# Key scales by halves on one bank, a third bank for other products, idle products moved, and a new order on every engine

## The chip, the cores and the metric

The kernel runs on 8 cores of one Trainium2 chip. Each core computes one half of the tokens of one of four batches, with the other half's tokens as keys of the first attention, and no core waits for another. The time is the device time in microseconds of the slowest core; a run gives one number, and the median of the runs counts. TensorE (PE) has a granted clock, shown as a share of 2.4 GHz; 0.50 is 1.2 GHz.

## The reference

A first attention with 16 heads of width 8 over 512 tokens and a modulation, then six layers of local attention (16 heads of width 64, window 32) and a feed-forward part:

```python
h = _layernorm(x) * (1 + ca) + sa
x = x + ga * _L0_attn_ref(h, ...)          # full softmax attention, 512 tokens
h = _layernorm(x) * (1 + cb) + sb
x = x + gb * _L0_ffn_ref(h, ...)
# _L0_ffn_ref, six times:
q = l2norm(q) * qs; k = l2norm(k) * ksc    # per head, width 64
q = q * cos * scale + rotate_half(q) * sin * scale
k = k * cos * inv + rotate_half(k) * sin * inv
x = local_attention(q, k, v) @ Wo + x      # window of 32 and the one before it, masked
x = (a * gelu(gate)) @ W2 + b2 + x         # after a layer norm
```

Tokens are shifted by one in half of the channels before both parts of a layer.

## The kernel before

Each core has 384 tokens as three chunks of 128 (f counts chunks over all layers, 0 to 17). The first part ("stage A") is 12 units u, one for each chunk and group of four heads: `maxima` (scores, for their maximum), `peaks` (a transposition), `exps` (scores again, less the maximum, then exp on ScalarE) and `weighted` (times the values). The second part ("stage B") has for each chunk the steps

- `heads` (queries and keys of one half, four for each chunk), `square_sums`, `norms`, `norm_parts` (POOL: one Newton step for the inverse norms, then the keys' norms split into parts), `norm_rows` (the parts turned into rows on TensorE, ScalarE copies them out), `scale` (a product that spreads the rows over the 128 rows of a key tile; VectorE multiplies it into kT),
- `values`, `scores` (the mask is added by a product first, then queries times keys), `weigh`, `prob_sums`, `blocks`, `move` and `fetch` (softmax, and the turn of the probabilities through memory), `apply` (times the values),
- `product`, `token_major`, `statistics`, `scaled`, `feature_major` (layer norm), `gate`, `up`, `down`.

Stage B's step names with half-chunk number n have two for each chunk. A chunk of layer i+1 needs the `down` of the same chunk in layer i.

Every engine runs its steps in one fixed order. The order comes from the tables PLACES_A and PLACES: each step has a number for each engine, and `order` sorts by it (`order_a` drops an idle step with a place of zero or less). Nothing but this sorting is planned; the waits follow from semaphores.

Banks of the product memory are handed out by `Ring` in the order of TensorE's steps: the next step on a ring takes the next bank and waits until the step that had it was drained. `bank_n` (banks 2 and 5) serves square_sums, norms, norm_rows and both halves of scale; `bank_b` (6 and 7) serves values, apply, product, token_major, feature_major, gate, up, down and write_out. Banks 0 and 1 are for heads, 3 and 4 for scores.

An idle product multiplies a tile of zeros and nothing reads it. There are four ahead of everything, 15 steps `idle` in stage A, and inside a unit's `peaks` as many as IDLE_A lists, with these columns.

## Time and profile before

| | us |
|---|---|
| runs shown | 465.22, 467.73, 467.98; median 467.73 |
| the profiled execution | 474.56 |
| its span, slowest core (0) | 472.7 |
| span of the fastest core (1) | 456.3 |
| PE busy | 406.8 (86%) |
| VectorE (DVE) busy | 309.1 (65%) |
| POOL busy | 257.6 (55%) |
| ScalarE (ACT) busy | 229.2 (48%) |

Busy shares are means over a start, six layers and an end with different limits. PE is matrix products, PEld the loading of their fixed operand. All durations below are of the profiled execution, and most of its core 0; a name as `psum<-kT,qT` is what an instruction writes and reads, and a product of float32 appears as two records. L numbers are lines of the kernel before.

### The profile page before, as it was taken

The numbers are of one execution on the slowest core, as the hardware profiler recorded it, in microseconds if no ns is written. First come the engines' busy times: TensorE is split into PE (matmuls) and PEld (weight loads), VectorE is DVE, ScalarE is ACT, GpSimd is POOL, SyncE is SP. The second block draws the span as 40 slices with busy tenths as digits, with TensorE's granted clock in tenths as the row PEclk, the third lists the DMA queues.
The fourth block names the chain that finished last, engine by engine and source line by source line (L and its number), as shares of the span: only waits on it lengthen the run. The fifth ranks groups of instructions, "written<-read, shape, count | busy, mean of one in ns | idle before, by whom it ended". The sixth has DMA issues, their size and how long they took to land. (4 is left out here: it accounts for less than half of the span.)

```text
span 472.7 us, 15233 instructions; the slowest of 8 cores (456.3 to 472.7 us)
## 1 busy us (share of the span) xinstructions
PE 406.8 (86%) x6358; PEld 307.8 (65%) x6358; DVE 309.1 (65%) x666; ACT 229.2 (48%) x462; POOL 257.6 (55%) x358
## 2 busy tenths in 40 slices
PE   7999999867788898988989799897998879898674
PEld 3344566646665787667875688766886668766563
DVE  2233378624788568866788657885688766787632
ACT  1122355545463566545765357654566446653421
POOL 2000001005998369873798637985479844989300
PEclk9655699978999999999999899998999999999986
DMA  7890000002246426645555445664457634545400
GB/s 190 254 281 1 1 3 2 1 1 73 107 148 202 135 91 223 201 152 166 192 218 195 145 152 179 228 210 135 135 181 267 205 113 143 188 151 182 147 24 17
DMA packets 43504, 66.62 MB, mean 141 GB/s; under 512 B 4590, under 2 KB 22892, under 8 KB 42668
## 3 DMA queue, kind: packets, MB, share of 16 engines
q1 hardware_dynamic: 42860, 64.63, 42.1%
q10 hardware_dynamic: 576, 1.02, 0.8%
q8 instruction: 50, 0.82, 0.7%
q14 instruction: 18, 0.15, 0.1%
HBM read 28.48 MB, written 9.63 MB: 81 GB/s over the span
## 5 line engine op out<-in xcount | busy, mean ns | idle before, releaser
L958 DVE SCALAR_TENSOR_TENSOR turned<-psum,small,tabs 128x512 f32<-128x512 f32 x108 | 75.7, 738 | 16.4 <-ACT turned L1172 16.2
L690 PE MATMUL psum<-r_in,wqkv 128*128 128x128 f32 x576 | 77.2, 284 | 3.8 <-DVE r_in L1046 2.8
L690 PEld LDWEIGHTS psum<-r_in,wqkv 128*128 128x128 f32 x576 | 70.3, 195 | 10.2 <-DVE r_in L1046 3.8
L1286 POOL TENSOR_TENSOR turned<-turned,tabs 128x512 f32<-128x512 f32 x36 | 45.9, 1276 | 15.3 <-ACT turned L1172 15.3
L1256 POOL TENSOR_TENSOR rstd_a<-var_a,halves_a 128x1 f32<-128x1 f32 x3 | 1.6, 549 | 93.2 <-DVE var_a L939 93.2
L766 PE MATMUL psum<-pxT,v 128*64 128x64 f32 x1152 | 44.0, 233 | 9.4 <-issue 4.4
L766 PEld LDWEIGHTS psum<-pxT,v 128*64 128x64 f32 x1152 | 39.3, 145 | 18.6 <-issue 7.4
L1301 POOL TENSOR_TENSOR qT<-turned,swapped 128x512 f32<-128x512 f32 x36 | 46.8, 1299 | 6.8 <-DMA swapped<-turned 6.0
L1171 ACT ACTIVATE sq<-psum 128x512 f32<-128x512 f32 x36 | 21.5, 597 | 54.1 <-PE psum L690 54.0
L1301 POOL TENSOR_TENSOR keys_raw<-turned,swapped 128x512 f32<-128x512 f32 x36 | 45.7, 1270 | 0.0
L1338 POOL TENSOR_TENSOR px<-px,rd 128x512 f32<-128x512 f32 x36 | 37.7, 1048 | 11.7 <-DVE rd L991 10.8
L904 DVE TENSOR_REDUCE peaks<-psum 128x1 f32<-128x512 f32 x48 | 31.0, 684 | 17.4 <-PE psum L618 15.7
L1333 POOL TENSOR_TENSOR sdiff<-sdiff,rqs 128x512 f32<-128x512 f32 x36 | 37.5, 1042 | 8.7 <-DVE sdiff L985 8.7
L1209 ACT COPY v<-psum 128x512 f32<-128x512 f32 x36 | 21.0, 585 | 36.6 <-DMA v<-v 36.6
L699 PE MATMUL psum<-wqkv,r_in 128*128 128x512 f32 x72 | 38.7, 619 | 0.0
L1126 ACT ACTIVATE pT<-psum 128x512 f32<-128x512 f32 x48 | 26.1, 595 | 22.4 <-PE psum L635 22.4
L792 PE MATMUL psum<-hn,w 128*128 128x128 f32 (+1 forms) x216 | 33.2, 300 | 4.4 <-ACT onT L1215 3.8
L776 PE MATMUL psum<-onT,wo 128*128 128x128 f32 x288 | 36.3, 279 | 0.2
L551 PE MATMUL psum<-idle 128*128 128x384 f32 (+2 forms) x58 | 34.5, 719 | 1.4 <-DVE idle L812 1.3
L751 PE MATMUL psum<-kT,qT 64*32 64x64 f32 x2304 | 31.0, 224 | 4.9 <-DVE kT L975 4.8
L1344 POOL TENSOR_TENSOR rstd<-var,mhalf 128x1 f32<-128x1 f32 x18 | 9.9, 552 | 45.4 <-DVE var L1019 45.4
L776 PEld LDWEIGHTS psum<-onT,wo 128*128 128x128 f32 x288 | 33.5, 192 | 1.4 <-ACT hid L1229 0.3
(153 smaller groups left out, 775.8 us busy)
## 6 DMA issues: line engine op xcount, KB each, us to landing
swapped<-turned SPq DMA_DIRECT2D x72, 256.0 KB, 2.6
wqkv<-in_wqkv SPq DMA_DIRECT2D x6, 1536.0 KB, 8.3
scratch<-pt SPq DMA_DIRECT2D x36, 256.0 KB, 2.5
pxT<-scratch SPq DMA_DIRECT2D x72, 128.0 KB, 2.8
v<-v SPq DMA_DIRECT2D x36, 192.0 KB, 2.5
wo<-in_wo SPq DMA_DIRECT2D x6, 512.0 KB
w<-in_w SPq DMA_DIRECT2D x6, 341.0 KB
v<-v SPq DMA_DIRECT2D x24, 64.0 KB, 2.5
```

Of the source, the lines that this page charges most:

```text
L551: engine.matmul(into[:, 0:n], idle[:, 0:P], idle[:, 0:n], start=True, stop=True)
L690: m = engine.matmul(bank(h % 2)[:, m_ * P:(m_ + 1) * P], wqkv[:, i % 2, which, c0:c0 + P], shifted(r_in, t), start=True, stop=True)
L699: engine.matmul(bk, shifted(r_in, t), wqkv[:, i % 2, 2, half * HU * DH:(half + 1) * HU * DH], start=True, stop=True).then_inc(fills, 1)
L751: m = engine.matmul(score_banks[WIN * w_:WIN * (w_ + 1), hp, j * 2 * WIN:(j + 1) * 2 * WIN], qT[rows, f % 2, m_, t0:t0 + WIN], kT[rows, i ...
L766: m = engine.matmul(bk[64 * hp:64 * hp + 64, (2 * j + s_) * 64:(2 * j + s_) * 64 + 64], v_, pxT[:, n % 2, s_, :, MU * hp + j, :], start=Tr ...
L776: m = engine.matmul(bk[:, 0:P], wo[:, i % 2, j, :], onT[:, j // MU, j % MU, :], start=j == 0, stop=j == HP - 1)
L792: m = engine.matmul(bk[0:n, c * P:(c + 1) * P], w1[:, f // ST % 2, c0:c0 + n], hn[:, :], start=True, stop=True)
L958: engine.scalar_tensor_tensor(out=turned[:, h % NROT, part, :, :], in0=x_, scalar=vec(("ks" if which else "qs", i)), in1=tab, op0=ALU.mult ...
L1286: engine.tensor_tensor(part, part, cos, ALU.mult).then_inc(s_cosines, 1)
L1301: engine.tensor_tensor(into, turned[:, h % NROT, 0, :, :], swapped[:, h % NSWAP, :, :], ALU.add).then_inc(s_rot, 1)
L1333: engine.tensor_tensor(sdiff[:, n % 2, :, :], sdiff[:, n % 2, :, :], r_, ALU.mult).then_inc(s_weigh, 1)
L1338: engine.tensor_tensor(px[:, n % 2, :, :, :], px[:, n % 2, :, :, :], r_, ALU.mult).then_inc(s_pn, 1)
```

## The change

- `scale` becomes two steps, one for each half, each of four products. All steps of the norms share bank 2; bank 5 joins the ring of the other products, which has three banks now.
- POOL splits a key's inverse norm into three bfloat16 parts in place of two float32 ones (two more operations for each chunk), and the rows, their transposition and the products of scale are bfloat16.
- The mask is added by two products over half of the rows each (64 of 128), with a selector in place of the identity; the mask constants are twice as long.
- All places are new. None of the 15 `idle` steps has a place above zero, so none is left; IDLE_A has more columns. For the last two chunks of the last layer IDLE_END lists idle products ahead of token_major, feature_major, up, down and write_out, on the bank that the step itself then takes.

```diff
-IDLE_A = ((), (128,), (384,), (), (256,), (256,), (384, 384,), (384,), (), (256,), (384, 384,), ())
+IDLE_A = ((256,), (384, 384,), (), (384,), (384, 384,), (384,), (384, 384,), (384, 384,), (256,), (384,), (384, 256,), (256,))
+END_KINDS = ("product", "token_major", "feature_major", "gate", "up", "down", "write_out")
+IDLE_END = ((), (), (), (128,), (384, 384,), (384, 384,), (), (), (), (128,), (), (128,), (), (256,))
...
-    "norm_rows": dict(tensor=((10.075,), (24.422,), (37.011,),), scalar=((17.802,), (32.242,), (40.464,),)),
+    "norm_rows": dict(tensor=((9.131,), (24.486,), (40.412,),), scalar=((11.595,), (19.627,), (31.59,),)),
...
-    bank_b = ring("b", (6, 7))
-    bank_n = ring("n", (2, 5))
+    bank_b = ring("b", (5, 6, 7))
+    bank_n = ring("n", (2,))
...
+        def idle_late(into, reps):
+
+            engine.matmul(into[:, 0:reps * P].rearrange("p (a q) -> p a q", a=reps), ident,
+                          ident.rearrange("p (a q) -> p a q", a=1).broadcast_to([P, reps, P]), start=True, stop=True)
...
                     pe.wait_ge(*ring_.free(*step))
+                    if kind in END_KINDS and step[1] >= NCH - 2:
+                        for cols in IDLE_END[END_KINDS.index(kind) * 2 + step[1] - (NCH - 2)]:
+                            idle_late(bk, cols // P)
...
-                f, = k
+                n, = k
+                f, half = divmod(n, 2)
+                rows = slice(SC * half, SC * (half + 1))
                 pe.wait_ge(s_selr, 1)
-                for half in range(2):
-                    pe.wait_ge(*bank_n.free("scale", 2 * f + half))
                 pe.wait_ge(*bank_n.empty("norm_rows", f))
-                for m_, half in itertools.product(range(MU), range(2)):
-                    rows = slice(SC * half, SC * (half + 1))
-                    m = engine.matmul(bank_n.bank("scale", 2 * f + half)[:, m_ * P:(m_ + 1) * P], selr[rows, m_, :],
-                                      rnT[rows, f % 2, :], start=True, stop=True)
-                    if m_ == MU - 1:
-                        m.then_inc(bank_n.filled, 1)
+                for m_ in range(MU):
+                    m = engine.matmul(bk[:, m_ * P:(m_ + 1) * P], selr[rows, m_, :], rnT[rows, f % 2, :], start=True, stop=True)
+                m.then_inc(fills, 1)
...
-                mask = masks_b[:, 1 if t == 0 else 0, :].rearrange("p (k j) -> p k j", k=1).broadcast_to([P, MU, 2 * WIN])
+                windows = masks_b[:, 2:4, :].rearrange("p v j -> p (v j)")
                 for hp in range(2):
-                    engine.matmul(score_banks[:, hp, :].rearrange("p (k j) -> p k j", k=MU), ident_b[:, :], mask, start=True,
-                                  stop=False, skip_group_check=True)
+                    rows = slice(DH * hp, DH * (hp + 1))
+                    mask = masks_b[rows, 1 if t == 0 else 0, :].rearrange("p (k j) -> p k j", k=1)
+                    engine.matmul(score_banks[:, hp, :].rearrange("p (k j) -> p k j", k=MU), windows[rows, :],
+                                  mask.broadcast_to([DH, MU, 2 * WIN]), start=True, stop=False, skip_group_check=True)
...
-                engine.tensor_copy(r_hi.bitcast(F32R), r_k).then_inc(s_newton, 1)
+                engine.tensor_copy(r_hi, r_k).then_inc(s_newton, 1)
                 pool.wait_ge(s_newton, done + 5)
-                engine.tensor_tensor(r_lo, r_k, r_hi, ALU.subtract).then_inc(s_parts, 1)
+                engine.tensor_tensor(left, r_k, r_hi, ALU.subtract).then_inc(s_newton, 1)
+                pool.wait_ge(s_newton, done + 6)
+                engine.tensor_copy(r_mid_, left).then_inc(s_newton, 1)
+                pool.wait_ge(s_newton, done + 7)
+                engine.tensor_tensor(r_lo, left, r_mid_, ALU.subtract).then_inc(s_parts, 1)
```

Three places on TensorE show the new order. The lines of the changed program are some 10 higher. First the start, from the products on hT to the first `pack` (`selg`); L593 and L603 are `rope`, L584 and L594 make ct, L597 and L607 the values, L576 and L586 the gates. Before:

```order
L576 MATMUL psum<-sig,wmod 128x1 x4
L593 MATMUL psum<-hT,wa 128x512
L584 MATMUL psum<-hT,small 128x512
L593 MATMUL psum<-ct,wa 128x512
L593 MATMUL psum<-hT,wa 128x512
L593 MATMUL psum<-ct,wa 128x384
L551 MATMUL psum<-idle 128x384
L597 MATMUL psum<-wa,ct 128x128 x4
L593 MATMUL psum<-ct,wa 128x384
L551 MATMUL psum<-idle 128x384 x2
```

and now:

```order
L603 MATMUL psum<-hT,wa 128x512 x2
L594 MATMUL psum<-hT,small 128x512
L607 MATMUL psum<-wa,ct 128x128 x4
L603 MATMUL psum<-ct,wa 128x512
L603 MATMUL psum<-ct,wa 128x384
L586 MATMUL psum<-sig,wmod 128x1 x4
L603 MATMUL psum<-ct,wa 128x384 x2
```

The idle products are gone, both products on hT stand ahead of the one that makes ct, and the gates stand behind it. Second, the middle of a layer, from the transposition of the rows of the second chunk (L717, now L728) to the norms of the third (L713, now L723); L690 and L700 are heads, L742 and L753 masks, L751 and L762 scores, L727 and L738 scale. Before:

```order
L717 MATMUL psum<-small,rn 64x128
L727 MATMUL psum<-rnT,selr 128x128 x8
L699 MATMUL psum<-wqkv,r_in 128x512
L690 MATMUL psum<-r_in,wqkv 128x128 x4
L742 MATMUL psum<-masks_b,ident_b 128x256 x2
L751 MATMUL psum<-kT,qT 32x64 x32
L690 MATMUL psum<-r_in,wqkv 128x128 x4
L699 MATMUL psum<-wqkv,r_in 128x512
L707 MATMUL psum<-sq,pairsel 32x128 x16
L713 MATMUL psum<-small,nsq 128x128
```

and now:

```order
L728 MATMUL psum<-ident_b,rn 64x128
L700 MATMUL psum<-r_in,wqkv 128x128 x4
L738 MATMUL psum<-rnT,selr 128x128 x4
L753 MATMUL psum<-masks_b 128x256 x2
L762 MATMUL psum<-kT,qT 32x64 x32
L738 MATMUL psum<-rnT,selr 128x128 x4
L700 MATMUL psum<-r_in,wqkv 128x128 x4
L717 MATMUL psum<-sq,pairsel 32x128 x16
L723 MATMUL psum<-small,nsq 128x128
```

Heads moved between the transposition and the first scale, the scores stand between the two scales, and both values (L699) moved out behind, so the square sums follow heads. Third, the same layer a little earlier, from the gate of the last chunk of the layer before (L792, now L803) to its down (L798, now L809). Before:

```order
L792 MATMUL psum<-hn,w 128x128 x2
L792 MATMUL psum<-hn,w 85x128
L792 MATMUL psum<-hn,w 128x128 x2
L792 MATMUL psum<-hn,w 85x128
L713 MATMUL psum<-small,nsq 128x128
L798 MATMUL psum<-hid,w 128x128 x3
```

and now:

```order
L803 MATMUL psum<-hn,w 128x128 x2
L803 MATMUL psum<-hn,w 85x128
L803 MATMUL psum<-hn,w 128x128 x2
L803 MATMUL psum<-hn,w 85x128
L738 MATMUL psum<-rnT,selr 128x128 x4
L700 MATMUL psum<-r_in,wqkv 128x128 x4
L809 MATMUL psum<-hid,w 128x128 x3
```

A scale and a product of heads stand where one transposition stood.

## Rows read from the trace of the kernel before

**Rows 1.** Spans and mean granted clock by core.
```profile
core 0: 472.7 us, clock 0.927
...
core 1: 456.3 us, clock 0.965
```

**Rows 2.** Stretches of core 0: length, busy (count) of PE, PEld, DVE, ACT, POOL; PEclk, DMA.
```profile
16.00:38.00 22.00, 21.22 (x42) 8.03 (x41) 6.86 (x16) 4.14 (x7) 0.00 (x0) 0.50 0.83 252
...
38.00:53.00 15.00, 15.00 (x49) 7.57 (x50) 6.93 (x12) 4.18 (x8) 0.00 (x0) 0.50 0.01 2
```

**Rows 3.** Stretches of core 1, same columns.
```profile
12.00:16.00 4.00, 3.35 (x4) 0.79 (x3) 0.75 (x1) 0.61 (x1) 0.00 (x0) 0.60 0.99 321
...
16.00:28.40 12.40, 11.49 (x38) 4.63 (x39) 6.78 (x16) 3.32 (x7) 0.00 (x0) 1.00 0.97 296
...
28.40:53.00 24.60, 22.65 (x268) 14.53 (x268) 16.63 (x31) 12.15 (x23) 0.00 (x0) 1.00 0.17 50
```

**Rows 4.** PE in order of time, core 0, start: start, us, what, [idle before].
```profile
26.67 2.93 PE L551 MATMUL psum<-idle 128*128 128x384 f32 x4
...
37.93 0.79 PE L618 MATMUL psum<-k,q 32*128 32x512 f32 x2
...
51.24 2.93 PE L551 MATMUL psum<-idle 128*128 128x384 f32 x4
```

**Rows 5.** PE in order of time, core 1, start.
```profile
28.40 0.50 PE L618 MATMUL psum<-k,q 32*128 32x512 f32 x2
```

**Rows 6.** Stretches of core 0: one layer, and part of one.
```profile
184.50:241.40 56.90, 50.36 (x932) 41.21 (x930) 42.73 (x91) 32.03 (x65) 41.48 (x56) 1.00 0.56 185
...
232.00:256.00 24.00, 21.50 (x455) 16.15 (x453) 21.14 (x39) 13.93 (x32) 22.02 (x32) 1.00 0.64 224
```

**Rows 7.** PE in order of time, core 0, inside layers.
```profile
207.69 0.96 PE L751 MATMUL psum<-kT,qT 64*32 64x64 f32 x64 [1.39 <-DVE kT L975]
...
213.97 0.93 PE L792 MATMUL psum<-hn,w 128*128 128x128 f32 x6 [1.21 <-ACT onT L1215]
...
223.24 1.06 PE L690 MATMUL psum<-r_in,wqkv 128*128 128x128 f32 x8
...
235.37 0.38 PE L742 MATMUL psum<-masks_b,ident_b 128*128 128x256 bf16 x2
...
237.48 1.59 PE L792 MATMUL psum<-hn,w 128*128 128x128 f32 x12
...
240.36 0.91 PE L798 MATMUL psum<-hid,w 128*128 128x128 f32 x6 [1.18 <-DVE hid L1032]
...
244.86 0.66 PE L727 MATMUL psum<-rnT,selr 32*128 32x128 f32 x8 [0.49 <-ACT rnT L1192]
...
251.91 0.30 PE L713 MATMUL psum<-small,nsq 128*128 128x128 f32 x1 [0.48 <-ACT nsq L1179]
...
255.44 0.30 PE L717 MATMUL psum<-small,rn 128*64 128x128 f32 x1
```

**Rows 8.** POOL in order of time, core 0, inside a layer.
```profile
254.89 0.20 POOL L1324 CAST rn<-rn_k 128x16 fp32r<-128x16 f32 x1
...
255.17 0.22 POOL L1326 TENSOR_TENSOR rn<-rn_k,rn 128x16 f32<-128x16 f32 x1
...
255.35 1.04 POOL L1333 TENSOR_TENSOR sdiff<-sdiff,rqs 128x512 f32<-128x512 f32 x1
```

**Rows 9.** PE in order of time, core 0, the end.
```profile
449.73 0.30 PE L785 MATMUL psum<-small,xn 128*128 128x128 f32 x1 [2.53 <-DVE xn L1026]
...
461.05 0.33 PE L785 MATMUL psum<-small,xn 128*128 128x128 f32 x1 [1.94 <-DVE xn L1026]
...
461.93 2.93 PE L792 MATMUL psum<-hn,w 128*128 128x128 f32 x12 [0.55 <-ACT hn L1221]
```

**Rows 10.** Groups of instructions: busy us, mean ns | idle before, releaser.
```profile
L690 PEld LDWEIGHTS psum<-r_in,wqkv 128*128 128x128 f32 x576 | 70.3, 195 | 10.2 <-DVE r_in L1046 3.8 <-DVE turned L958 3.4 <-issue 1.2
...
L742 PEld LDWEIGHTS psum<-masks_b,ident_b 128*128 128x128 bf16 x72 | 7.1, 105 | 0.8
```

More of the change, by code:

```diff
@@ new lines @@
+    "idle": dict(tensor=(-10.762, -1.845, -0.208, -2.769, -64.539, -61.955, -3.462, -3.941, -16.286, -3.388, -2.742,
+            -0.797, -0.848, -6.571, -13.313, -3.933, -7.729, -10.404, -14.25,)),
+    "silu": dict(vector=-62.021),
+    "mod": dict(scalar=-70.239, tensor=-54.403, vector=-11.829),
+    "gates": dict(tensor=2.076, vector=0.985),
+    "norm": dict(vector=-29.735, gpsimd=-27.913),
+    "normed": dict(vector=-10.158),
+    "hT": dict(tensor=-24.188, scalar=-28.872),
+    "ct": dict(tensor=-5.153, scalar=-11.264),
@@ L158 @@
+    "tokens": dict(scalar=(45.718, 48.272, 47.698,)),
+    "normed2": dict(vector=(48.967, 64.992, 55.534,)),
+    "rT": dict(tensor=(52.545, 48.182, 49.695,), scalar=(50.172, 53.315, 47.733,)),
 }
@@ L208 @@
 TAIL = 0
[L209 removed]
+LOADS = (30.098, 72.073, 3.913)
 PLACES = {
[L211 to L249 removed]
@@ new lines @@
+    "weigh": dict(gpsimd=((41.097, 33.042,), (46.791, 57.678,), (62.758, 66.271,),)),
+    "prob_sums": dict(vector=((30.084, 27.612,), (39.36, 39.462,), (52.475, 54.943,),),
+        gpsimd=((38.716, 42.983,), (62.055, 62.049,), (67.409, 66.897,),)),
+    "blocks": dict(vector=((34.83, 28.342,), (39.6, 43.796,), (55.021, 56.593,),)),
+    "move": dict(sync=((50.566, 63.175,), (61.855, 44.331,), (74.976, 75.242,),)),
+    "fetch": dict(sync=((54.773, 49.884,), (66.446, 65.178,), (76.595, 76.712,),)),
@@ L470, in build @@
             bank_b.fill(*step)
-        if step[0] in ("square_sums", "norms", "norm_rows"):
+        if step[0] in ("square_sums", "norms", "norm_rows", "scale"):
             bank_n.fill(*step)
-        if step[0] == "scale":
-            for half in range(2):
-                bank_n.fill("scale", 2 * step[1] + half)
     for step in plan["scalar"]:
@@ L559, in tensor @@
             for ring_ in (bank_a, bank_m, bank_b, bank_n):
-                if step in ring_.turn and kind not in ("maxima", "scale"):
+                if step in ring_.turn and kind != "maxima":
                     bk, fills = ring_.bank(*step), ring_.fills(*step)
@@ L1473, in constants @@
     selr = np.zeros((2 * SC, MU, P), f)
-    for h, part, m, hp in itertools.product(range(2), range(2), range(MU), range(2)):
+    for h, part, m, hp in itertools.product(range(2), range(3), range(MU), range(2)):
         selr[SC * h + 2 * MU * part + 2 * m + hp, m, 64 * hp:64 * hp + 64] = 1
@@ L1478, in constants @@
     ok = (j >= q) & (j <= q + WIN)
-    masks = np.zeros((P, 2, 2 * WIN), f)
-    masks[:] = np.where(np.tile(ok, (4, 1)), 0.0, NEG)[:, None, :]
-    masks[0:WIN, 1, 0:WIN] = NEG
+    masks = np.zeros((2, 2, WIN, 4, 2 * WIN), f)
+    masks[:, :, :, 0:2] = np.where(ok, 0.0, NEG)[None, None, :, None, :]
+    masks[:, 0, :, 1, 0:WIN] = NEG
+    q = np.arange(WIN)
+    for w in range(4):
+        masks[:, min(w, 1), q, 2 + w // 2, w % 2 * WIN + q] = 1
+    masks = masks.reshape(P, 4, 2 * WIN)
     c["masks"] = masks
```

154 lines of the change are left out of this document (70 added, 84 removed), and 13 rows, old and new, of tables (scalar, vector).

## Prediction

> **What bounds the kernel now.** I read the spans of the cores first [rows 1]. The slowest core sets the time: core 0 took 472.7 us where core 1, with the same program, took 456.3. The reader is to see that 16.4 us of the profiled execution are no property of the instruction stream. The stretches say where they went: from 16 to 53 us core 0 had a granted clock of 0.50 (1.2 of 2.4 GHz) with TensorE busy for 21.22 us of 22 and 15.00 of 15 [rows 2], while core 1 had 1.00 from 16 us on [rows 3]. So the first maxima of the first attention begin at 37.93 us on core 0 [rows 4] and at 28.40 on core 1 [rows 5]. At the low level TensorE is the bound of the start, and a part of what it runs there is idle products: the pair at 26.67 alone took 2.93 us [rows 4].
>
> Then the layers. One takes 56.9 us with TensorE busy for 50.36 and POOL for 41.48 [rows 6]. Neither is full, but in 232 to 256 us POOL is busy for 22.02 of 24, so there the two alternate as the bound. TensorE's waits that the change can touch are of 0.5 to 1.4 us [rows 7]. Last the end: the work runs through one chunk at a time, TensorE waits 2.53 and 1.94 us for the normed tokens, and the twelve passes of gate and up that take 1.59 us in a layer [rows 7] take 2.93 there [rows 9].
>
> **The start.** All 15 idle steps go; the four products ahead of everything stay. On core 0 six of them lie between the input's arrival and the first maxima. The pair of rows 4 gives 1.46 us for each, so 8.8 us come off a stretch in which TensorE hardly waits; 37.93 becomes 29 to 30. It cannot be much earlier, since core 1 at full clock came there at 28.40 and waits for VectorE in between (11.49 busy of 12.4, [rows 3]). After that point nothing is saved: the places inside the units go from 3200 columns in IDLE_A and six steps of 384 (5504 in all) to 5632.
> What I can't read is the clock. On core 0 it came back just after a pair of idle products at 51.24 us [rows 4]. In the new order the second unit has such a pair, the next stands in the fifth, and the order ahead of them now starts with three full-height products in a row (two on hT, then the one that makes ct), where before one of them stood behind others. I take it that the clock is back by the second unit: the slowest core gains about 9 us. If it came back only in the fifth, three more units would run at the low level. Core 1 does between five and six units in the 22.65 us of products of 28.4 to 53 us [rows 3], about 4.1 each, and the first maxima take 0.79 us for 0.50 [rows 4, 5]: 2.4 us more for each unit, up to 4 where all scales with the clock, 7 to 12 in all, and the gain would be nil. If the early row of full products brings it back before the packs, the gain reaches 14. A core like core 1 may lose some microseconds; that costs nothing as long as it stays below the slowest. **Start: -9 us (-14 to 0).**
>
> The Trainium skill (TensorE: Matmul & The Clock Gate, "What's actually happening") has it that the half rate is the default and that activity releases it; by that rule taking away early products is a risk for every core, not a gain for the one at the low level. Rows 2 and 4 agree with it in part: TensorE was busy all the time at the low level and still was not let up until the pair at 51.24.
>
> **The layers.** Gains for one layer: the wait for hid at 240.36 (1.18) goes, as a product of heads (1.06 for eight passes, at 223.24) and a scale now stand between up and down; the wait of scale for its rows (0.49, and one like it in the third chunk) goes, with heads or an apply put between; the wait of up for a free bank (1.21, released by the copy of onT) shrinks by about 0.8 with three banks, since the product behind it needs the same copy; the mask pairs, 0.38 each, can run on two halves of the rows at once, worth 0 to 0.19 (the half of 0.38), 0.1 taken, times six. Sum -3.5 (1.18 + 0.9 + 0.8 + 0.6) [rows 7].
> Losses for one layer: norms now follows the square sums of the second chunk directly, 0.48 as in the place that has this already (251.91); scores follows scale in the second chunk, so the multiplication into kT lies open, 0.6 (0 if VectorE has slack, 1.4 as in the wait at 207.69); the square sums of the third chunk directly follow heads, so ScalarE's squaring lies open, 0.7, somewhat more than the 0.48 of a shorter copy; the rows of the third chunk's scales (255.44, no wait now) have one group of products less ahead of them, about as long as the 1.06 of heads, and POOL's two more operations come in front: 0.28 and 0.18 from start to start [rows 8], 0.46 for each chunk. That makes 1.1 to 1.5 there. The scales: eight products in 0.66 become two groups of four bfloat16 ones, between 0.33 and 0.6 each; I take 0.45, so +0.24 times three. Sum +3.6 to +4.0, which cancels the gains.
> I don't take the sum as it is. The losses stand in the stretch where POOL leads, ahead of two waits that can swallow TensorE's delay (1.39 at 207.69, and the bank's). Half a microsecond for each layer is left as a gain, -3 us in six. Ends: all of the losses and the upper price for kT and POOL, +1.5 each; gains alone with half of the losses swallowed, -2 each. **Layers: -3 us (-12 to +9).**
>
> The Trainium skill (TensorE: Matmul & The Clock Gate, Part 3, "The mechanism") lets a weight load overlap a product in flight only where the row groups differ; the old scale alternated two groups, the new one stays on one, and by that rule its groups of four would not overlap. The trace is against it: the products of heads stay on all rows, each has a load of 195 ns [rows 10], and eight still take 1.06 us [rows 7].
>
> At nothing I put: the bfloat16 transposition of the rows (same size, one instruction); masks with twice the columns, loaded with the constants before any scores; POOL's fills for the next layer, now ahead of its first cosines, where they wait for an apply, but the rotation behind waits for a transfer anyway; the fetch behind a second move on SP's queue. Were their covers gone, they are inside the +1.5.
>
> **The end.** Two pairs of idle products ahead of the last transpositions of normed tokens, and four single ones, fill the waits of 2.53 and 1.94 us [rows 9]. At full clock a pair takes about 1.5 us and fits; gate and up then fall from 2.93 to 1.59, in the last two chunks, -2.7 at most, and a small rest is lost in the singles. If the level is low when they begin, a pair takes 2.93 and sticks out by 0.4 and 1.0. **End: -2.5 us (-3.5 to +1.5).**
>
> Sum against the profiled execution's own 474.56 us: -9 -3 -2.5 = -14.5, so **460 us**. The median of the runs shown is 467.73, 6.8 below that execution: in those runs the slowest core must have lost less of the start, so against them only about 2 of the 9 us count, and 460 is 1.6% below the median. Differences under 1% I take for no change.
>
> **Rivals.** *The clock stays down until the fifth unit.* Same bound as before with less to do; start 0, the rest as forecast: 474.6 - 5.5 = 469. For it: single idle products did not bring it back on core 0 for 35 us. Against: core 1 came back after a mean of 0.60 in 12 to 16 us, with no idle product between [rows 3].
> *POOL and the single bank.* The rows of the third chunk's scales come later by POOL's two operations in each of three chunks and by POOL's order, TensorE stands at them, and since all four steps of the norms share one bank, nothing of the next chunk can pass. It decides from about 2 us more for each layer than is swallowed; at the upper end, +1.8 times six, 474.6 - 11.5 + 11 = 474, slower than the runs before. For it: 22.02 of 24. Against: POOL waits elsewhere, 41.48 of 56.9.
> *The waits really go.* -2 in each layer: 474.6 - 11.5 - 12 = 451.
> *Loads don't overlap on one row group.* The scales take 4 x (105 ns of a bfloat16 load, [rows 10], plus 82 ns, an eighth of 0.66) = 0.75 each, +0.84 in 18 chunks, 15 us on the path: about 474.6 - 14.5 + 15 = 475. It is what the rule of the Trainium skill named above would do here.
>
> **How the numbers follow.** Forecast 0.50, clock late 0.20, POOL and bank 0.12, waits gone 0.14, loads 0.04. The forecast's own spread (its start term alone covers 5 us) puts a fifth of it above 463. Faster by over 1% (below 463.1): 0.40 + 0.14 = 0.54; slower by over 1% (above 472.4): 0.12 + 0.04, less what of these ends below it, 0.14; the rest 0.32. The range from 450 to 472 takes in the clock case and the edge of the waits case and leaves out the two that come later. Forecast alone: 455 to 465.
>
> **What would show it.** Right: first maxima near 30 us on the slowest core, spans of the cores within some 10 us of each other, gate and up of the last chunk under 2 us, no wait at down of the third chunk, layers of 56 to 57. Wrong: a granted clock of 0.50 beyond 45 us on several cores, or over 2 us of waiting ahead of the transposition of rows in the third chunk, or layers over 58.

## The result and the profile after

The changed kernel is slower: 485.28 us (median of four runs, 484.19 to 488.86) beside 467.86 for the kernel before (465.22 to 471.12), a ratio of 1.036, 95% interval 1.028 to 1.044. Its profiled execution took 486.0 us. The prediction was 460, within 450 to 472: wrong in size and in sign. The medians and ranges here hold all timed runs of a kernel, and the ratios leave out runs in which a whole die was slow or that lie over 1.5% above the fastest of the same kernel.

The spans of the cores come first again. Before, two of the eight were slow, core 0 of [rows 1] and core 2 with 472.6 us; now all eight take over 474 us:

```profile
core 0: 484.2 us, clock 0.919
...
core 4: 474.2 us, clock 0.942
```

The fastest core now takes 474.2 us where core 1 took 456.3 before. The stretches of [rows 3] and [rows 2], core 1 first, then core 0:

```profile
12.00:16.00 4.00, 3.99 (x6) 1.20 (x4) 0.76 (x2) 0.00 (x0) 0.00 (x0) 0.64 1.05 335
16.00:28.40 12.40, 8.74 (x37) 5.59 (x38) 6.82 (x17) 4.51 (x8) 1.18 (x3) 0.73 0.97 303
28.40:53.00 24.60, 20.13 (x152) 12.71 (x152) 12.22 (x22) 7.96 (x15) 0.00 (x0) 0.58 0.13 40
...
16.00:38.00 22.00, 16.76 (x62) 9.52 (x61) 11.68 (x25) 6.42 (x12) 1.18 (x3) 0.66 0.81 247
38.00:53.00 15.00, 12.08 (x93) 7.78 (x92) 7.84 (x14) 6.05 (x12) 0.00 (x0) 0.61 0.00 1
```

On core 1 the granted clock from 28.4 to 53 us is 0.58 where it was 1.00, and 152 records of products stand there where 268 did. Core 0 has a higher clock than before in these two stretches, and gets its first maxima as early as forecast, but not what comes behind them [rows 4]:

```profile
29.20 0.79 PE L628 MATMUL psum<-k,q 32*128 32x512 f32 x2
...
37.65 2.93 PE L553 MATMUL psum<-idle 128*128 128x384 f32 x4
```

The second row is the pair of idle products of the second unit. Behind it the clock came back, on core 0 at 40.6 us and on the others between 38.8 and 44.3; on all eight it fell again between 42.2 and 51.1 us, for 7 to 10 us.

Inside a layer TensorE has new waits in place of the old ones [rows 6, 7]:

```profile
193.40:250.95 57.55, 51.16 (x944) 40.80 (x949) 42.74 (x91) 32.21 (x64) 43.07 (x63) 1.00 0.55 182
```

```profile
244.01 0.28 PE L753 MATMUL psum<-masks_b 64*128 64x256 bf16 x2
...
246.54 0.39 PE L738 MATMUL psum<-rnT,selr 32*128 32x128 bf16 x4
...
247.86 0.88 PE L809 MATMUL psum<-hid,w 128*128 128x128 f32 x6
...
250.36 0.33 PE L723 MATMUL psum<-small,nsq 128*128 128x128 f32 x1 [0.38 <-ACT nsq L1190]
...
257.50 0.85 PE L762 MATMUL psum<-kT,qT 64*32 64x64 f32 x64 [0.90 <-POOL qT L1312]
260.54 1.08 PE L717 MATMUL psum<-sq,pairsel 128*32 128x128 f32 x32 [0.78 <-DVE kT L986]
...
265.75 0.22 PE L728 MATMUL psum<-ident_b,rn 128*64 128x128 bf16 x1 [1.37 <-POOL rn L1343]
...
277.63 0.30 PE L796 MATMUL psum<-small,xn 128*128 128x128 f32 x1 [0.86 <-DVE xn L1037]
```

Down (L809) starts without a wait, the mask pair takes 0.28 for 0.38 us, a half's scale 0.39. The row at 257.50 is a wait for the queries that POOL turns, the one at 260.54 a wait for the shared bank: the square sums read nothing of kT, but take bank 2 when VectorE has read the scale out of it. The row at 265.75 is the wait for the rows of the third chunk, which had none at 255.44 before. POOL's part of it, the four operations on rn that stand for the two of [rows 8], 0.28 us from start to start:

```profile
239.85 0.20 POOL L1337 CAST rn<-rn_k 128x16 bf16<-128x16 f32 x1
240.13 0.22 POOL L1339 TENSOR_TENSOR rn_left<-rn_k,rn 128x16 f32<-128x16 f32 x1
240.41 0.20 POOL L1341 CAST rn<-rn_left 128x16 bf16<-128x16 f32 x1
240.69 0.22 POOL L1343 TENSOR_TENSOR rn<-rn_left,rn 128x16 bf16<-128x16 f32 x1
```

The end answers to [rows 9]: shorter waits for the normed tokens, and gate and up at full clock.

```profile
464.17 0.33 PE L796 MATMUL psum<-small,xn 128*128 128x128 f32 x1 [1.15 <-DVE xn L1037]
465.51 1.59 PE L803 MATMUL psum<-hn,w 128*128 128x128 f32 x12
...
474.04 0.33 PE L796 MATMUL psum<-small,xn 128*128 128x128 f32 x1 [0.65 <-DVE xn L1037]
```

One table carries the rest. It is worked out from the traces, mean of the eight cores, in us: the end of the first attention (ScalarE's last copy into r_in there, smallest and largest core behind it), the low clock (0.50) up to there, the first layer, the mean of layers two to five, and the last layer with what follows it (borders are VectorE's last write of r_in for a layer). The kernels are those of the experiments below.

| kernel | first attention ends | low clock | layer 1 | layers 2-5 | last + end |
|---|---|---|---|---|---|
| before | 100.5 (94-112) | 25 | 73.8 | 57.4 | 58.5 |
| after | 110.7 (107-115) | 44 | 77.8 | 58.4 | 56.4 |
| e1 start of before | 96.8 (94-107) | 12 | 78.0 | 58.7 | 57.0 |
| e2 idle steps back | 117.8 (116-120) | 38 | 77.8 | 58.9 | 57.2 |
| e3 before, no idle steps | 107.5 (106-109) | 59 | 74.4 | 57.5 | 58.8 |
| e4 before, start of after | 110.2 (108-113) | 44 | 74.9 | 57.7 | 58.5 |
| e5 orders of before | 101.8 (94-108) | 28 | 89.7 | 65.2 | 63.5 |
| e6 two operations fewer | 110.3 (109-113) | 42 | 74.8 | 58.0 | 56.3 |
| e7 two banks each | 110.5 (107-115) | 43 | 80.2 | 61.4 | 60.7 |
| e8 no idle in units | 115.0 (110-119) | 82 | 77.4 | 58.6 | 57.2 |
| e9 e3, units' idle of after | 106.0 (103-108) | 44 | 74.6 | 57.7 | 58.8 |
| e10 before, idle at the end | 97.0 (92-105) | 16 | 73.8 | 57.4 | 55.5 |
| e11 e1 and e6 | 95.7 (93-99) | 11 | 75.1 | 58.0 | 57.4 |
| e12 before, single bank | 95.8 (93-102) | 15 | 87.7 | 65.9 | 63.6 |
| e13 e9, early steps of after | 105.4 (103-107) | 44 | 74.8 | 57.9 | 58.2 |
| e14 after, whole masks | 110.6 (109-114) | 43 | 77.6 | 59.0 | 56.4 |
| e15 before, POOL as after | 98.7 (94-106) | 21 | 77.1 | 58.2 | 58.3 |
| e16 waits filled | 95.9 (93-103) | 15 | 74.0 | 57.3 | 55.4 |
| e17 e16, six ahead | 97.5 (94-101) | 16 | 75.3 | 58.1 | 56.1 |
| e18 e16, half masks | 97.1 (93-107) | 17 | 74.6 | 57.5 | 55.8 |

From before to after the mean core loses 16.1 us of span: +10.2 in the first attention, +4.0 in the first layer, +3.9 in layers two to five (four times 0.98), -2.1 at the end.

Layers of the same instructions in the same order differ from trace to trace: in the order of before the first takes 73.8 to 75.3 and layers two to five 57.3 to 58.1 (eight traces: before, e3, e4, e9, e10, e13, e16, e17), in the new order 77.4 to 78.0 and 58.4 to 58.9 (four: after, e1, e2, e8). A difference of a few tenths between two traces shows nothing by itself.

A part of what the layers lose is the clock, and in the first layer that is most of it. Core 0's first layer before, then after:

```profile
111.80:185.30 73.50, 62.67 (x1185) 50.60 (x1183) 52.42 (x108) 41.23 (x83) 57.08 (x78) 1.00 0.42 139
...
114.70:193.40 78.70, 66.22 (x1121) 52.03 (x1128) 52.09 (x104) 41.70 (x82) 58.36 (x84) 0.89 0.40 136
```

Mean of the cores, the clock was low for 1.0 us of the first layer before and for 13.9 after; 12.4 with the start of before (e1), 3.0 with the start of after in the kernel before (e4). So this low clock comes with the layers' part of the change. Cores that had it for 6.8 us of that layer take 75.6 and 76.2 us in the order of before (one each of e13 and e17) and 76.4 and 76.6 in the new one (e8, e1): at the same clock 0.6 us of the 4.0 is left, an estimate from four cores.

### The profile page after: what moved, and what is told of

Same layout as the page of the kernel before. It is cut to its first block and busy times, and to the rows that moved or that the text cites. A ratio compares the mean times of both kernels' runs of the same rounds, so it can differ in the third digit from the quotient of the medians.

```text
span 484.2 us, 15262 instructions; the slowest of 8 cores (474.2 to 484.2 us)
## 1 busy us (share of the span) xinstructions
PE 408.7 (84%) x6356; PEld 310.1 (64%) x6356; DVE 309.8 (64%) x666; ACT 232.7 (48%) x462; POOL 264.9 (55%) x394
## 5 line engine op out<-in xcount | busy, mean ns | idle before, releaser
L700 PE MATMUL psum<-r_in,wqkv 128*128 128x128 f32 x576 | 81.6, 289 | 4.1 <-DVE r_in L1057 2.8
L700 PEld LDWEIGHTS psum<-r_in,wqkv 128*128 128x128 f32 x576 | 71.4, 197 | 9.2 <-DVE r_in L1057 3.8
L1208 ACT ACTIVATE px<-sdiff 128x512 f32<-128x512 f32 x36 | 24.6, 682 | 55.4 <-POOL sdiff L1350 55.4
L777 PEld LDWEIGHTS psum<-pxT,v 128*64 128x64 f32 x1152 | 37.7, 142 | 11.0 <-issue 6.3
L777 PE MATMUL psum<-pxT,v 128*64 128x64 f32 x1152 | 42.1, 230 | 2.9 <-DMA pxT<-scratch 1.7
L709 PE MATMUL psum<-wqkv,r_in 128*128 128x512 f32 x72 | 40.0, 638 | 0.0
L762 PE MATMUL psum<-kT,qT 64*32 64x64 f32 x2304 | 31.6, 229 | 9.6 <-DVE kT L986 5.9
L762 PEld LDWEIGHTS psum<-kT,qT 64*32 64x32 f32 x2304 | 25.9, 107 | 14.7 <-issue 7.6
L993 DVE TENSOR_REDUCE smax<-psum 128x8 f32<-128x512 f32 x36 | 24.9, 691 | 15.4 <-PE psum L762 14.8
```

The costliest lines, as they stand in the source:

```text
L700: m = engine.matmul(bank(h % 2)[:, m_ * P:(m_ + 1) * P], wqkv[:, i % 2, which, c0:c0 + P], shifted(r_in, t), start=True, stop=True)
L709: engine.matmul(bk, shifted(r_in, t), wqkv[:, i % 2, 2, half * HU * DH:(half + 1) * HU * DH], start=True, stop=True).then_inc(fills, 1)
L762: m = engine.matmul(score_banks[WIN * w_:WIN * (w_ + 1), hp, j * 2 * WIN:(j + 1) * 2 * WIN], qT[rows, f % 2, m_, t0:t0 + WIN], kT[rows, i ...
L777: m = engine.matmul(bk[64 * hp:64 * hp + 64, (2 * j + s_) * 64:(2 * j + s_) * 64 + 64], v_, pxT[:, n % 2, s_, :, MU * hp + j, :], start=Tr ...
```

## The experiments

**The start: e1 to e4.** Theory: the idle steps held TensorE's clock, and without them it falls on every core. Rival: the new order of the first attention is slow by itself. e1 gives the changed kernel the start of before, e4 is its mirror:

```diff
-IDLE_A = ((256,), (384, 384,), (), (384,), (384, 384,), (384,), (384, 384,), (384, 384,), (256,), (384,), (384, 256,), (256,))
+IDLE_A = ((), (128,), (384,), (), (256,), (256,), (384, 384,), (384,), (), (256,), (384, 384,), ())
...
+    turn = iter([step for _, step in order_start(engine)])
```

> The changed kernel with the first attention (its idle steps, the table of its idle products and the order of all its steps on every engine) in the order of the kernel before; the layers and the end stay as changed. In the trace the changed kernel's core 0 left the first attention at 113.8 us and took 370.4 from there to the end of its span, the kernel before 110.9 and 361.8. If the start carries half of the loss and the layers the other half: the last transposition of the first attention at 94 to 97 us on most cores again, and 474 to 478 us. If all of the loss were in the layers: still 485. If all of it were in the start: 466 to 469.

Measured: 480.44 us (477.43 to 483.26), ratio 1.023 (1.006 to 1.039), a little above the 474 to 478 of half and half. The first attention ends at 96.8 on the mean core, but at 106.7 on the slowest; the layers stay as changed.

> The kernel before with the first attention of the changed kernel (its order on every engine, its idle products inside the units, no idle steps); the layers and the end stay as they were. Both theories of the start: the first attention ends at 104 to 114 on every core, 475 to 479. If the start costs nothing by itself and the loss is all in the layers: 466 to 469.

Measured: 481.03 (480.51 to 482.92), 1.025 (1.015 to 1.035), above the 475 to 479 expected; the end of its first attention, 110.2, is that of the changed kernel. So start and layers each carry a part. e3 takes only the idle steps from the kernel before:

```diff
-        if place > 0:
+        if place > 99:
             put(("idle", k), nth=(k,))
```

> The kernel before without its 15 idle steps (the products inside the units and the four ahead of everything stay); nothing else changes. Theory (clock): the granted clock is 0.50 for 17 to 35 us of the first 40 on every core, the first attention ends at 104 to 112, and the time goes from 468 to 474 to 479. Rival (order): the clock is as in the kernel before, the first maxima come earlier where the clock was low, and the time is 464 to 469.

Measured: 477.6 (475.01 to 482.81), 1.015 (1.004 to 1.026). Every core had the low clock for 55 to 65 us of the first attention and ended it at 106 to 109: the clock theory holds. e2 puts the steps back into the new order:

```diff
-        if place > 0:
+        if place > -99:
             put(("idle", k), nth=(k,))
```

> The changed kernel with the 15 idle steps of the kernel before put back ahead of the same step that followed them there; nothing else moves. Theory (clock): the early idle products kept TensorE at full clock on most cores, so with them the first attention ends at 94 to 97 us on most cores and the time is 474 to 478, as with the whole start of before. Rival (order): the new order of the first attention makes VectorE and ScalarE come late, and the low clock follows from the waits; then the first attention still ends at 105 to 113 on every core, and the added products cost 2 to 5 us: 485 to 489.

Measured: 495.6 (492.02 to 505.99), 1.054 (1.043 to 1.064), outside what either theory expected. The low clock shrank only from 44 to 38 us and the first attention ended 7 us later. The new order keeps a loss that the steps don't cure, and there they cost more than they bring; why so much more stays open.

**Idle products inside the units: e8 and e9.**

```diff
-IDLE_A = ((256,), (384, 384,), (), (384,), (384, 384,), (384,), (384, 384,), (384, 384,), (256,), (384,), (384, 256,), (256,))
+IDLE_A = ((),) * 12
```

> The changed kernel with no idle products inside the units of the first attention (5632 columns less); nothing else moves. In its trace these take 19.6 us of TensorE on core 1 from the first maxima on, some 10 of them at full clock in units five to ten, where TensorE is busy for 9.1 to 9.4 of 10 us. Theory (they lie on the path): the first attention ends 8 to 15 us earlier, at 95 to 101 us, whatever the clock. Rival (they hold the clock): the granted clock stays at 0.50 for 50 us or more and the first attention ends at 108 or later.

Measured: 492.28 (one run). My theory fell: without them the clock is low for 68 to 96 us and the end comes at 110 to 119. Core 1 of e8, in two stretches; TensorE has less to do and is slower:

```profile
28.40:53.00 24.60, 18.29 (x148) 12.40 (x146) 12.77 (x23) 8.66 (x17) 0.00 (x0) 0.50 0.15 45
...
53.00:110.00 57.00, 52.58 (x523) 38.67 (x523) 25.48 (x56) 23.43 (x47) 1.10 (x2) 0.56 0.01 2
```

e9 is e3 with the changed kernel's IDLE_A (5632 columns for 3200):

> The kernel before without its 15 idle steps, and with the idle products of the changed kernel inside the units (5632 columns for 3200); the order of all else is that of before. Measured so far: without the 15 steps and with 3200 columns the clock is low for 55 to 65 us of the first attention and its last transposition ends at 105 to 109; the changed kernel's start has 34 to 55 us of low clock and ends at 107 to 115. Theory (idle products in the early units bring the clock back, and the new order of the rest costs some 6 us by itself): low for 30 to 50 us, end at 98 to 103. Rival (the products inside the units cost what they bring): end at 105 to 112 here as well.

Measured: 478.41 (one run). Low for 38 to 51 us, as the theory had it, but end at 103 to 108: the rival's range holds six of the eight cores. The low clock is some 15 us shorter in all than in e3, and the end comes 1.5 us sooner.

**Which part of the order: e13.** With the units' idle products and no idle steps, the early steps alone stand in the changed order (the table is written shortly here):

```diff
+units = ("maxima", "peaks", "exps", "weighted", "outputs", "divide", "oT", "proj", "norm2", "tokens", "normed2", "rT")
+PLACES_A = {kind: (before if kind in units else after)[kind] for kind in after}
```

> The kernel before without its 15 idle steps and with the changed kernel's idle products inside the units; of the first attention, the steps up to the packs stand in the changed order, those of the units (maxima and all that follows) in the order of before. Measured: all in the order of before, the first attention ends at 106.0 us (mean of the eight cores); all in the changed order, 110.2. Theory (the units' order costs the 4 us): 105 to 107. Rival (the early order, which brings the packs later or the clock down sooner, costs them): 109 to 111.

Measured: 478.69 (one run), end at 105.4. All in the old order gives 106.0, all in the new one 110.2, at the same 44 us of low clock: the order of the units costs the 4 us. A part of it can be read from TensorE's rows. Before, core 1, maxima and the scores of another unit, on different rows (heads 0 and 1 of one unit, 2 and 3 of the other), start together:

```profile
56.27 0.50 PE L618 MATMUL psum<-k,q 32*128 32x512 f32 x2
56.28 0.66 PE L635 MATMUL psum<-q3m,k 32*128 32x128 f32 x8
```

After, core 1, a product over all rows of pT stands between them, both are of heads 0 and 1 and so on the same rows, and they run one after the other:

```profile
58.12 0.50 PE L628 MATMUL psum<-k,q 32*128 32x512 f32 x2
58.55 1.08 PE L660 MATMUL psum<-pT,vtok 128*32 128x128 f32 x32
59.56 0.66 PE L645 MATMUL psum<-q3m,k 32*128 32x128 f32 x8
```

Summed over the units, such pairs overlap for 7.5 us in e13 and 4.6 in e4 (mean of the cores). That this makes the 4 us is not shown: it was counted, not tried by itself. The Trainium skill (TensorE: Matmul & The Clock Gate, Part 3, "Packing small matmuls — row/col tiling") has it that small products on different tiles of the array can run at the same time; the rows of before agree, with starts 0.01 us apart.

**The layers: e5, e6, e7, e12, e15.** Theory: the new order's. Rival: POOL's two operations and the single bank.

```diff
-LOADS = (30.098, 72.073, 3.913)
+LOADS = (46.13, 99.812, 32.418)
...
-    "scale": dict(tensor=((14.225, 10.731,), (25.16, 25.834,), (43.972, 48.68,),),
+    "scale": dict(tensor=((11.959, 11.96,), (25.921, 25.922,), (39.246, 39.247,),),
...
```

> The instructions of the changed kernel (rows of the scales in three bfloat16 parts, one bank for the norms and three for the other products, masks on half of the array, idle products at the end) in the order of the kernel before, start and layers, with the two halves of a scale next to each other. By the traces, layers two to five take 57.4 us each in the kernel before (mean of the eight cores), 58.4 in the changed one and 58.7 with the start of before. Theory (order): the layers' loss is the new order's, so here they take 57.0 to 57.6, and with 2 us less in the last layer and the end the time is 0.99 to 1.00 of the kernel before. Rival (POOL and the single bank): the two operations more on POOL and the single bank carry it; here they take 58.2 to 59, or more, since nothing was moved to make room, and the ratio is 1.01 to 1.02.

Measured: 525.3 (521.04 to 533.04). Far beyond the rival too: 65.2 us a layer. e12 shows which part it was, in the kernel before:

```diff
-    bank_b = ring("b", (6, 7))
-    bank_n = ring("n", (2, 5))
+    bank_b = ring("b", (5, 6, 7))
+    bank_n = ring("n", (2,))
...
```

> The kernel before with the banks of the changed one: a single bank for the norms' four steps, three for the other products; the halves of a scale are made one after the other, the second when VectorE has read the first. The instructions of the changed kernel in this order took 65.4 us for a layer. Theory (the single bank does it): 63 to 66. Rival (POOL's two operations, where nothing was moved to make room for them): 57.5 to 60.

Measured: 516.6 (one run), 65.9 a layer. TensorE's waits on core 1: the second half's scale waits 18 times until VectorE has read the first, 29.3 us in all.

```profile
PE psum L727 <- DVE kT L975: 29.3, 18, 2.5
```

That is 4.9 of the 8.5 us that a layer takes more. The clock goes with it: in layers two to five it was low for 8.5 us of each, for 1.2 before (mean of the cores). So the single bank costs 8.5 us a layer, waits and clock together, where nothing makes room for it; in the new order layers with the same single bank take 58.4. e7 is the changed kernel with the two rings of before (the two ring lines above, the other way):

> The changed kernel with the banks of the kernel before: two for the norms' steps and scales, two for the other products. Theory (order): the layers stay within 0.3 us of 58.4. Rival (single bank): 57.4 to 57.9. If three banks for the products are worth what the prediction put on them (0.8 us for each layer), 59 to 59.5.

Measured: 503.64 and 534.86 (two runs, the trace is of the first), 61.4 a layer. The edit changes two things at once, a second bank for the norms and two for three of the other products, so 3 us a layer is the third bank's worth less what the second one brings, and the clock is in it (low for 4.0 us of a layer, for 0.4 in the changed kernel). What the single bank still costs can be read at one place: without it the square sums of the third chunk wait 0.69 us for ScalarE's squares, where the changed kernel waits 0.78 for the bank. So it is hardly the loss in the new order. What TensorE waits for on core 1 without the third bank, apply (L777) for ScalarE's copies of the values, 12 times:

```profile
PE psum L777 <- ACT v L1220: 10.3, 12, 0.9
```

e6 takes POOL's two operations from the changed kernel, e15 adds two to the kernel before:

```diff
-                engine.tensor_tensor(left, r_k, r_hi, ALU.subtract).then_inc(s_newton, 1)
-                pool.wait_ge(s_newton, done + 6)
-                engine.tensor_copy(r_mid_, left).then_inc(s_newton, 1)
-                pool.wait_ge(s_newton, done + 7)
-                engine.tensor_tensor(r_lo, left, r_mid_, ALU.subtract).then_inc(s_parts, 1)
+                engine.tensor_tensor(r_mid_, r_k, r_hi, ALU.subtract).then_inc(s_parts, 1)
```

> The changed kernel with two operations of POOL fewer in each chunk, as many as in the kernel before: the middle part of the scales' rows is made directly, and the third stays zero, so the rows have two bfloat16 parts and are less exact. Theory (order): layers two to five stay at 58.2 to 58.6 us (mean of the eight cores), at most 0.2 less. Rival (POOL): TensorE's wait for the rows in the third chunk (1.37 us) falls to 0.9 and the layers take 57.2 to 57.8.

Measured: 478.46 (one run): -3.0 us in the first layer, -0.4 in each of the next four; 0.6 of the later layers' 1.0 stays. The 58.0 lies between the two ranges, and TensorE's waits for the rows fall from 1.52 to 0.92 us a layer (mean of the cores), as the rival had it. Not all of the 3.0 is POOL's: the clock was low for 7.1 us of this first layer, for 13.9 of the changed kernel's. Cores with 6.8 us of it take 74.8 here and in e11 (14 cores) and 76.5 with the two operations (the two of e1 and e8), 1.7 more.

> The kernel before with two more operations on POOL in each chunk (the remainder of the scales' rows formed once more and copied, into a tile that nobody reads, ahead of the last subtraction): POOL's part of the change alone. Taking them out of the changed kernel gave 2.9 us in the first layer and 0.4 in each of the next four. Theory (the rows' way over POOL is on the path in both orders): the first layer goes from 73.8 to 75.5 to 77, layers two to five from 57.4 to 57.7 to 58.5. Rival (it was on the path only in the new order): 73.5 to 74.3 and 57.2 to 57.6.

Measured: 477.35 (one run): +3.3 in the first layer, +0.8 in each later one. The clock has its part here too, low for 5.7 us of the first layer: cores with 3.4 us of it take 76.2 (three cores) where those of the old order's other traces take 74.8 (23 cores), 1.4 more. The 58.2 of the later layers lies just above the 58.1 that e17 reaches without the operations. So POOL's way is on the path in both orders, in the first layer with 1.4 to 1.7 us, in the later ones with some tenths. TensorE's waits for rn on core 1, 95 to 190 us, before and then in e15:

```profile
PE psum L717 <- POOL rn L1326: 2.6, 2, 1.4
```

```profile
PE psum L718 <- POOL rn L1332: 4.2, 4, 2.0
```

**Do they add up? e11** is e1 with e6's edit.

> The changed kernel with the first attention in the order of before and with two operations fewer on POOL (two bfloat16 parts of the rows, the third zero). If the two findings add up: the first attention ends at 94 to 97 us on most cores, layer one takes 74 to 75.5, the next four 58.0 and the end 56.4; ratio to before 1.000 to 1.012. If the start's clock and POOL's order work against each other: layers of 58.5 or more and 1.02.

Measured: 475.28 (465.48 to 476.99) beside 472.17 (469.22 to 477.2): unclear. The parts add up as expected in the trace (95.7, 75.1, 58.0), the end at 57.4 lies a microsecond above.

**The masks: e14.**

```diff
-                    engine.matmul(score_banks[:, hp, :].rearrange("p (k j) -> p k j", k=MU), windows[rows, :],
...
+                    engine.matmul(score_banks[:, hp, :].rearrange("p (k j) -> p k j", k=MU), ident_b[:, :], mask, start=True,
...
```

> The changed kernel with the masks of the kernel before: one product on all rows for each half, from the identity. The prediction put 0.1 us on each of six pairs for each layer. Theory (the pairs lie on the path): layers two to five go from 58.4 (mean of the eight cores) to 58.9 to 59.3. Rival (they stand in a stretch in which TensorE waits anyway): 58.2 to 58.6.

Measured: 485.78 (one run); layers of 59.0, median of the cores 58.8 for 58.6. With one core at 60.4 the mean says 0.6 and the median 0.3; the clock was low for 1.2 us of a layer, for 0.4 in the changed kernel, so a part of this is the clock's.

**The end, and a version that beats both: e10, e16 to e18.** e10 adds IDLE_END and its products to the kernel before.

> The kernel before with the idle products of the end alone (two pairs of 384 columns for both of the last chunks ahead of feature_major, and the single ones). Theory (they hold the clock in the last chunks): the last layer and what follows, 58.4 us in the kernel before (mean of the cores) and 56.4 in the changed one, takes 56 to 57, and the time is 0.995 to 1 of before. Rival (the end's gain is the new order's): 58 to 59.

Measured: 474.31 (464.06 to 481.87) beside 472.17 (469.22 to 477.2): unclear in the time, since the start varies by more; in the trace the end is 3.0 us shorter. e16 adds to it three idle steps where TensorE waits early:

```diff
-    "idle": dict(tensor=(-26.897, -59.912, 19.042, 17.299, 13.365, 19.552, 9.932, 10.214, 21.388, -3.317, 14.892,
+    "idle": dict(tensor=(0.6, 4.5, 19.042, 17.299, 13.365, 19.552, 9.932, 10.214, 21.388, 16.5, 14.892,
```

> The kernel before with the idle products of the end, and three more early idle steps, each where TensorE waits 0.8 to 1.0 us on every core: ahead of the transposition of the first normed tokens, ahead of the first product on ct, and ahead of the first pack of the queries. Of 48 cores traced with the early order of before, 14 had the low clock for 15 us or more between 11 and 72 us, and the slowest core of a run is nearly always one of them. Theory (the waits let the clock fall): at most one or two of eight cores with a long low clock, and 0.97 to 0.99 of before. Rival (it falls for other reasons): the same share of cores, the added steps cost up to 1 us, and the ratio is 0.99 to 1.00.

Measured: 461.66 (458.68 to 465.96), ratio 0.985 (0.978 to 0.992): 0.8 to 2.2% faster than the kernel before, and so faster than both. Core 1 in two stretches of [rows 3]; the clock stays at 1.00, and 297 records of products stand where 268 did:

```profile
12.00:16.00 4.00, 3.87 (x10) 1.26 (x9) 0.78 (x2) 0.69 (x1) 0.00 (x0) 1.00 1.00 319
...
28.40:53.00 24.60, 22.78 (x297) 15.26 (x297) 17.38 (x33) 13.11 (x26) 0.00 (x0) 1.00 0.13 40
```

Of the cores in its timed runs 1 of 48 had a mean clock under 0.945; with the end's products alone (e10) it was 10 of 40, in the kernel before, timed beside e16, 21 of 88. One core of the profiled eight still fell, from 43 to 63 us.

> The kernel with the filled early waits and the idle products of the end (0.985 of before), with six idle products ahead of everything where it has four. In its profile five of eight cores still wait 0.9 to 2.0 us at 6 us for the activated signal of the modulation, and three of them show the low clock for 3.4 us behind that; one core had it from 42.7 to 63.2 us. Theory (each wait filled lowers the share of cores that fall): no low clock before 15 us, long ones on no more than one core, ratio to before 0.975 to 0.985. Rival (the remaining falls come later, from the waits inside the units): the same 0.985, or 0.5 to 1 us slower where the products reach past the wait.

Measured: 466.21 (460.62 to 470.87), 0.980 (0.964 to 0.996), beside runs of before with a median of 477.41. No core fell before 42 us, as the theory had it; three fell for 17 us from 43 on, where it allowed one. Filling the first wait did not lower that share, so the rival stands. The layers, with the instructions and the order of e16, took 58.1 for 57.3, with the clock low for 2.4 us of each for 1.0.

> The kernel with the filled early waits and the idle products of the end, with the masks of the changed kernel on half of the array. Taken out of the changed kernel they cost 0.6 us in each of layers two to five (59.0 for 58.4, mean of the cores, 0.3 by the median). Theory (the pairs lie on the path here too): these layers take 56.6 to 57.1 for 57.3, and the time is 0.975 to 0.985 of before. Rival (TensorE waits there anyway): 57.2 to 57.6 and 0.985.

Measured: 466.2 (459.06 to 499.41), 0.980 (0.961 to 1.000). Layers of 57.5 for e16's 57.3: no gain from the half masks in the old order.

## Why the prediction was wrong, by its steps

**The step that failed** is the start: -9 forecast, +10.2 measured on the mean core, +2.9 on the slowest of the profiled ones (111.8 to 114.7). Its first half was right: the six idle steps did come off, and the first maxima stand at 29.20 us on core 0. The clock did come back behind the second unit's pair, as forecast. What failed is that it stays: it fell again on every core, and on core 0 it was low for 42 us between the first maxima and the end of the first attention, for 28 before. With it fell the sentence that a core like core 1 may lose some microseconds at no cost. I priced the idle steps as load on a busy engine, from the one core on which they had failed to bring the clock back; on the others they held it. Without them it falls on all eight (e3: low for 55 to 65 us), and the spread of the cores, which I counted as a reserve, is used up. The aside on the Trainium skill (TensorE: Matmul & The Clock Gate, "What's actually happening"), that the half rate is the default and taking away early products a risk for every core, was the better forecast. The rival "the clock stays down until the fifth unit" came nearer, but for one core only and at no loss, and the clock did not stay down, it came back and fell again. A second part was not foreseen at all: the order of the units costs 4 us at the same total of low clock (e13 against e4). Of the signs named for being right, all but the layers' came: maxima near 30 us, spans within 10.0 us of each other, gate and up under 2 us, no wait at down. None of them looks at the clock behind the first maxima; the sign of being wrong that does, 0.50 beyond 45 us on several cores, came too.

**The layers** were forecast at -0.5 each; the first took 4.0 more, the next four 1.0 each. Two steps failed. All six layers were taken alike, with no term for the clock, and most of the first layer's 4.0 goes with the low clock there (13.9 us for 1.0). Why the new order draws it stays open; in that layer TensorE's waits for ScalarE's squares grew from 0.8 to 4.5 us (mean of the cores), and without POOL's two operations the low clock is half as long (e6). And the half microsecond of gain rested on two waits that should swallow the losses; TensorE waits 7.1 us in each of layers two to five, for 6.6 before (mean of the cores), which is about the plain sum of the listed waits, so little was swallowed.

The listed gains came: no wait at down, masks of 0.28, scales of 0.39 (0.45 taken). So did the losses that were listed, two of them by another cause: norms 0.38 (0.48), the third chunk's rows 1.37 (1.1 to 1.5), the second chunk's scores 0.90 (0.6), which the profile puts down to POOL's qT and not to VectorE's kT, and the third chunk's square sums 0.78 (0.7), for the bank and not for the squares. POOL's two operations were mis-sized: they take 0.56 us for each chunk (0.46 taken), and the sum had them ahead of the third chunk's rows alone, where the first layer pays for about three chunks, 1.4 to 1.7 us at the same clock (e6, e15). The wait for xn, 0.86, was not in the sum (0.15 a layer before, 0.88 after, mean of the cores). Of the rival "POOL and the single bank", POOL is shown in the first layer; the single bank is not, since the new order covers it (e12 against the changed kernel), and two banks each are worse (e7). The third bank, 0.8 forecast, is worth about 3, clock included. What the 0.6 us left in each later layer (e6) is made of stays open. The 0.6 for the masks is not shown: 0.3 to 0.6 in one order, nothing in the other.

**The rival on the loads** fell: four bfloat16 products of a scale on one row group take 0.39 us, far from 0.75.

**The end** was right: -2.5 forecast, -2.1 measured, and -3.0 where the products of the end are the only edit (e10). No pair sticks out: gate and up take 1.59, then 0.93 and 0.83, for 2.93.

## What to carry to other kernels

Idle products of a tuned kernel are not load until a run without them says so: look at the core that keeps its clock, not only at the one that lost it, and fill the short early waits before anything else is taken away. Where the slowest of eight cores sets the time, a cost that is even on all of them counts in full, however far most were below the slowest. A resource that is made scarcer (one bank for two) and the order that covers it have to be judged together: each without the other cost 3 to 8.5 us a layer here, a lower clock included. And a sum of waits at full clock holds only where the clock is full: look at the granted clock of every stage before and after, also of one that had no trouble with it.

## What was not expected of the hardware

The same early instruction stream draws a different clock on each core and in each run: of 56 cores traced with the start of before (seven kernels), 17 had the low clock for 13 us or more at a stretch in their first 72 us, and others not at all. The Trainium skill (TensorE: Matmul & The Clock Gate, "What's actually happening") calls the moment of the change run-variable; these traces agree. And a full TensorE did not bring the clock back on core 0 before: it was busy for 15.00 of 15 us at 0.50 [rows 2], with products of 32 rows, single idle ones between, and the pair at 51.24 behind which it rose. On the changed kernel's core 1 it came back at 38.8 us, behind a pair of idle products on all rows; such a pair had not brought it back at 26.67 us on core 0 before [rows 4], so what the engine did is not the whole of it.
